# Keys ahead of queries and queries by halves at the entry of the second attention; packed query-key products and a new order of output-factor passes in the solve of the first

**Profile.** One profiled execution on the slowest core, in us unless ns is written; L12 is line 12 of the kernel. 1 busy time (PEld: TensorE's weight loads), 2 busy tenths in 40 slices (PEclk: granted clock), 3 DMA queues, 4 the chain that ended last, 5 costly groups with the idle time before them and its releaser, 6 DMA issues.

```text
span 215.4 us, 3737 instructions; the slowest of 8 cores (211.4 to 215.4 us)
## 1 busy us (share of the span) xinstructions
PE 196.1 (91%) x1307; PEld 130.0 (60%) x1307; DVE 154.5 (72%) x359; ACT 98.2 (46%) x188; POOL 110.4 (51%) x196
## 2 busy tenths in 40 slices
PE   6998999989999998877979999998875999999993
PEld 6737974434798896533223433434322999998992
DVE  5558888995999484639687898877983467863960
ACT  5476201001211054366268887787785553333320
POOL 2522697997599991000156766666473366350000
PEclk9997589999999999699688999999998899999999
DMA  5300000000000000306702811011010700005201
GB/s 134 89 0 3 2 0 0 2 0 3 0 0 0 3 0 0 97 3 182 176 10 56 264 48 32 20 52 50 2 53 2 179 19 0 0 5 122 73 13 38
DMA packets 10994, 9.32 MB, mean 43 GB/s; under 512 B 1328, under 2 KB 9408, under 8 KB 10976
## 3 DMA queue, kind: packets, MB, share of 16 engines
q1 hardware_dynamic: 10688, 8.69, 15.2%
q10 hardware_dynamic: 288, 0.39, 0.8%
HBM read 7.82 MB, written 1.26 MB: 42 GB/s over the span
## 4 chain that ended last, share of the span: by engine, by line
PE 48%; DVE 32%; issue 6%; DMA 6%; ACT 5%; POOL 1%; DVEq 0%; ACTq 0%; SPq 0%; POOLq 0%
PE psum L1615 6%; PE psum L1573 5%; PE psum L1680 4%; DVE sh L1109 4%; DVE sprod L1107 3%; DVE tb L1079 3%; DVE negm L1190 3%; DMA wmod_sb<-wmod 3%; PE psum L1600 3%; PE psum L1644 2%; PE psum L1389 2%; PE psum L1645 2%; PE psum L1646 2%; PE psum L1430 2%; DVE wz L1090 2%
## 5 line engine op out<-in xcount | busy, mean ns | idle before, releaser
L1190 DVE TENSOR_REDUCE negm<-psum 128x1 f32<-128x512 f32 x64 | 41.1, 686 | 9.0 <-PE psum L1573 6.9
L886 ACT ACTIVATE ex<-psum 128x1024 f32<-128x1024 f32 x32 | 32.8, 1024 | 9.9 <-PE psum L1600 9.6
L1644 PE MATMUL psum<-h_hi,w_hi 128*128 128x256 f32 x72 | 26.3, 365 | 0.0
L1573 PE MATMUL psum<-ks,qs 64*128 64x512 bf16 x64 | 22.8, 405 | 1.4 <-ACT ks L871 0.9
L924 ACT ACTIVATE ex<-psum 128x256 f32<-128x256 f32 x36 | 13.7, 382 | 22.5 <-PE psum L1646 22.5
L1293 DVE TENSOR_TENSOR hid<-psum,ex 128x256 f32<-128x256 f32 x36 | 14.7, 422 | 12.5 <-ACT ex L924 12.1
L1615 PE MATMUL psum<-ex,v_ext 128*32 128x256 f32 x256 | 21.3, 406 | 0.0
L1645 PE MATMUL psum<-h_hi,w_lo 128*128 128x256 f32 x72 | 20.8, 289 | 0.0
L1646 PE MATMUL psum<-h_lo,w_hi 128*128 128x256 f32 x72 | 20.7, 288 | 0.0
L1680 PE MATMUL psum<-hid,w_down 128*128 128x256 f32 x72 | 20.5, 382 | 0.1
L720 POOL TENSOR_TENSOR qs<-mrows,qs 128x256 bf16<-128x256 bf16 x16 | 10.7, 668 | 16.6 <-ACT mrows L879 14.7
(11 more groups left out here) (263 smaller groups left out, 405.2 us busy)
## 6 DMA issues: line engine op xcount, KB each, us to landing
w_raw<-w_experts SPq DMA_DIRECT2D x9, 256.0 KB, 2.7
w_down<-w_experts SPq DMA_DIRECT2D x1, 1152.0 KB, 7.4
cb_first<-combine_rows SPq DMA_DIRECT2D x8, 128.0 KB, 3.5
ex<-combine_rows SPq DMA_DIRECT2D x8, 128.0 KB, 3.6
score_rows<-parts SPq DMA_DIRECT2D x2, 240.0 KB, 3.5
qs<-score_rows SPq DMA_DIRECT2D x2, 240.0 KB, 4.2
ks<-score_rows SPq DMA_DIRECT2D x2, 240.0 KB, 4.2
wmod_sb<-wmod ACTq DMA_DIRECT2D x1, 384.0 KB, 5.7
```

The costliest lines, as they stand in the source:

```text
L886: act.activation(ex[:, n % NX], psum[:, 3 + 2 * (n % 2):5 + 2 * (n % 2), :], ACT.Exp, scale=SCALE).then_inc(s_ex, 1)
L1190: dve.tensor_reduce(negm[:, w % 2, i // 2, i % 2:i % 2 + 1], ring_bank(u), AX, ALU.max, negate=True).then_inc(s_rel_dve, 1)
L1573: pe.matmul(dst, qs[head(g), p, tt * P:(tt + 1) * P], ks[head(g), p, :], start=True, stop=True, tile_position=(64 * g, 0)).then_inc(s_ring, 1)
L1644: pe.matmul(dst, w_hi[:, e, columns], rhs_hi, start=start, stop=False, skip_group_check=True)
```

**Old kernel.**

- time, median of 3: 217.62 us (216.72 to 217.81)
- the profiled execution's own time: 217.11 us
- its span on the slowest core (core 7): 215.4 us (cores 211.4 to 215.4)
- PE busy: 196.1 us (91%)
- DVE busy: 154.5 us (72%)
- POOL busy: 110.4 us (51%)
- ACT busy: 98.2 us (46%)
- mean granted TensorE clock of core 7: 0.945

**Task.**

```python
def step(S, inp):                      # gated delta rule, one token
    q_t, k_t, v_t, a_t, b_t = inp
    Sk = jnp.einsum('bhij,bhj->bhi', S, k_t)
    S = a * (S - b * Sk[..., :, None] * k_t[..., None, :]) + b * v_t[..., :, None] * k_t[..., None, :]
    o = jnp.einsum('bhij,bhj->bhi', S, q_t)
    return (S, o)
...
h = rmsnorm(X, norm1_w)                # second half of the block
q = (h @ wq).reshape(B, S, N_HEADS, D_HEAD)
k = (h @ wk).reshape(B, S, N_HEADS, D_HEAD)
v = (h @ wv).reshape(B, S, N_HEADS, D_HEAD)
attn = jax.nn.softmax(jnp.einsum('bshd,bthd->bhst', q, k) * scale, axis=-1)
ctx = jnp.einsum('bhst,bthd->bshd', attn, v).reshape(B, S, d)
X = X + ctx @ wo
h2 = rmsnorm(X, norm2_w).reshape(B * S, d)
...                                     # router, top 2 of 8 experts, shared expert
x = x + gb * out                       # x: (8, 512, 128)
```

**Change tried.** In the solve, the query-key products are made only for pairs with row at or behind column: 36 of the 64 entries of a chunk, packed by column (288 instead of 512 columns for each of 8 components). GpSimd makes them by column over all components instead of by component, TensorE sums them in two groups of columns, and ScalarE packs the mask in 8 small copies. Of the first half's 8 output-factor passes, four now stand behind the transfers three to six (one each) and four behind the last, where before two stood behind the transfers six and seven and six behind the last.

At the entry, the key projection comes first and is split and placed first, in halves of columns ahead of the wait for both halves of the input. The queries' first half is projected, split, placed and stored with it; the second half is projected behind the values, its rest and parts are made in the first turn and its rows are stored and loaded last. Queries of the pairs 0 and 1 are placed by halves (the second halves in the turns 5 and 6), the keys of pair 1 ahead of the first scores. The values leave PSUM in 3 copies instead of 12, two of them at other places in the order. One keep-warm matmul in the first turn is gone.

```diff
-    WARM_SCORES = 1
-    FACTORS_AFTER = (0, 0, 0, 0, 0, 1, 1, 6)
+    FACTORS_AFTER = (0, 0, 1, 1, 1, 1, 0, 4)
+    QK_NEAR = 3
...
-                if i == 0 and w + 1 < PLACED:
+                if i == 0 and 1 < w + 1 < PLACED:
                     steps.append(("place_k", w + 1, 0))
...
                 if i == 1 and w + 1 < PLACED:
                     steps.append(("place_q", w + 1, 0))
+                    if w == 0:
+                        steps.append(("late_part", 0, 0))
+                if i == 1 and 0 <= w - 5 < Q_HALVES:
+                    steps.append(("place_q", w - 5, 1))
+                if i == 3 and w == 0:
+                    steps.append(("values_out", 2, 0))
...
-        order = [("place_q", 0, 0), ("place_k", 0, 0)]
+        placed_first = [("place_k", 0, 0), ("first_q", 0, 0), ("place_k", 1, 0)]
+        order = placed_first + [("late_rest", 0, 0), ("values_out", 1, 0)]
...
+            store(1, 5, 1, 0, True, s_p1, 1, every, s_stored[1])
+            store(0, 0, 3, 0, True, s_p1, 2, soon, s_stored[0])
+            store(1, 3, 2, 0, False, s_p2, 1, every, s_stored[1])
+            store(0, 3, 2, 1, True, s_p2, 2, soon, s_stored[0])
+            store(1, 0, 3, 0, False, s_p3[1], 1, every, s_stored[1])
+            store(0, 5, 1, 2, True, s_p3[0], 1, soon, s_stored[0])
             sp.wait_ge(s_rows_set, 1)
...
+            load(1, every, s_spread[1])
+            load(0, soon, s_spread[0])
...
+            load(0, late, s_spread_late)
...
-            for d in range(DH):
-                pool.tensor_tensor(amp[:, d], q4[:, d].unsqueeze(3).broadcast_to([P, N, C, C]),
-                                   k4[:, d].unsqueeze(2).broadcast_to([P, N, C, C]), ALU.mult).then_inc(s_amp, 1)
+            for j in range(C):
+                pool.tensor_tensor(qkp[:, :, qk_at[j]:qk_at[j + 1]].rearrange("p d (n i) -> p d n i", n=N), q4[:, :, :, j:C],
+                                   k4[:, :, :, j:j + 1].broadcast_to([P, DH, N, C - j]), ALU.mult).then_inc(s_amp, 1)
...
+            act.wait_ge(s_dmq, 1)
+            for j in range(C):
+                act.activation(qk_column(masks, j), dmq[:, :, j:C, j], ACT.Copy).then_inc(s_packed, 1)
             act.wait_ge(s_ams, 1)
-            act.activation(am[:, :, :, :].rearrange("p n i j -> p (n i j)"), bank(3), ACT.Copy).then_inc(s_amc, 1)
+            act.activation(am[:, :], bank(3)[:, 0:QK], ACT.Copy).then_inc(s_amc, 1)
...
+            first_part(1, 1, bank(4), slice(0, T))
+            first_part(2, 0, bank(3)[:, 0:HT], half_of(0))
+            second_part(1, 1, slice(0, T))
+            second_part(2, 0, half_of(0))
+            first_part(3, 0, bank(6)[:, 0:HT], half_of(1))
...
             def values_out(j):
-
-                for tt in range(NT):
-                    pairs = v_ext[:, tt].rearrange("p (j g) c -> p j g c", g=2)[:, j:NP:GP, :, GC * j:GC * j + DH]
-                    dve.tensor_copy(pairs, bank(5).rearrange("p (t j g d) -> p t j g d", t=NT, g=2, d=DH)[:, tt, j:NP:GP]).then_inc(s_v, 1)
+                pairs = v_ext[:, :, :, :].rearrange("p t (j g) c -> p t j g c", g=2)[:, :, j:NP:GP, :, GC * j:GC * j + DH]
+                dve.tensor_copy(pairs, bank(5).rearrange("p (t j g d) -> p t j g d", t=NT, g=2, d=DH)[:, :, j:NP:GP]).then_inc(s_v, 1)
...
+            rest_of(1, 1, bank(4), slice(0, T))
+            rest_of(2, 0, bank(3)[:, 0:HT], half_of(0))
+            third_part(1, 1, slice(0, T))
+            third_part(2, 0, half_of(0))
             dve.wait_ge(s_place, 1 + GP + 2 * len(QPART))
             dve.wait_ge(s_vp, 1)
-            for j in range(GP - 1):
-                values_out(j)
-
-            u = ("place_k", 0, 0)
-            dve.wait_ge(s_ring, place_of[u] + 1)
-            dve.tensor_scalar(ks[head(1), 0, :], ring_bank(u)[head(1)], ones_rows[head(1), 0:1], None, ALU.add).then_inc(s_k0, 1)
-            values_out(GP - 1)
+            values_out(0)
...
             pe.wait_ge(s_vz, 1)
-            for d in range(DH):
-                pe.wait_ge(s_amp, d + 1)
-                last = pe.matmul(bank(3), ident[:, :], amp[:, d].rearrange("p n i j -> p (n i j)"), start=(d == 0), stop=(d == DH - 1), skip_group_check=True)
+            for done, columns in ((QK_NEAR, slice(0, qk_at[QK_NEAR])), (C, slice(qk_at[QK_NEAR], QK))):
+                pe.wait_ge(s_amp, done)
+                for d in range(DH):
+                    last = pe.matmul(bank(3)[:, columns], ident[:, :], qkp[:, d, columns], start=(d == 0), stop=(d == DH - 1), skip_group_check=True)
...
-            pe.wait_ge(s_hTf, 1)
-            pe.wait_ge(s_hTf_dve, 1)
-            for i in range(2):
-                pe.matmul(bank(3 + i), w_attn_sb[:, i, :], hTf[:, :], start=True, stop=True).then_inc(s_qk, 1)
+            for h, rows_out in enumerate((s_hTf, s_hTf_dve)):
+                pe.wait_ge(rows_out, 1)
+                last = pe.matmul(bank(4)[:, half_of(h)], w_attn_sb[:, 1, :], hTf[:, half_of(h)], start=(h == 0), stop=True, skip_group_check=True)
+            last.then_inc(s_qk, 1)
+            pe.matmul(bank(3)[:, 0:HT], w_attn_sb[:, 0, :], hTf[:, half_of(0)], start=True, stop=True).then_inc(s_qk, 1)
             by_token(5, hTf, w_attn_sb[:, 2, :]).then_inc(s_vp, 1)
+            pe.matmul(bank(6)[:, 0:HT], w_attn_sb[:, 0, :], hTf[:, half_of(1)], start=True, stop=True).then_inc(s_qk, 1)
...
+            def first_placements():
+                k0, q0, k1 = (take(u) for u in placed_first)
...
+                pe.wait_ge(s_p3[1], 1)
+                placed_part(k0, 1, 2, 0, every).then_inc(s_ring, 1)
+                pe.wait_ge(s_p3[0], 1)
+                placed_part(q0[:, 0:HT], 0, 2, 0, soon).then_inc(s_ring, 1)
+                placed_part(k1, 1, 2, 1, every).then_inc(s_ring, 1)
...
-                if w == 0 and i == TPH * 2 - 1:
-                    keep_warm(WARM_SCORES, bank(7)[:, 0:HT], oT[:, 0:HT])
```

More of the change, by code:

```diff
@@ L59, in adaln_block @@
     PLACED = 3
+    Q_HALVES = 2
     GP = 3
@@ L187, in adaln_block @@
         s_mask = sem("masks")
+        s_dmq = sem("query_masks")
+        s_packed = sem("query_masks_packed")
         s_place = sem("attention_constants")
@@ L228, in adaln_block @@
             dmq = gb("dmq", [P, N, C, C])
-            am = gb("am", [P, N, C, C])
+            qk_at = [N * sum(C - i for i in range(j)) for j in range(C + 1)]
+            QK = qk_at[C]
+            am = gb("am", [P, QK])
+            masks = gb("masks", [P, QK])
             tmp = gb("tmp", [P, D])
@@ L496, in adaln_block @@
         readers = {"place_q": (s_rel_act, "place_q"), "place_k": (s_rel_act, "place_k"), "maxima": (s_rel_act, "maxima"),
-                   "scores": (s_rel_dve, "scores"), "context": (s_rel_dve, "context"),
+                   "first_q": (s_rel_dve, "first_q"), "scores": (s_rel_dve, "scores"), "context": (s_rel_dve, "context"),
                    "context_rows": (s_rel_act, "context_rows"), "output_projection": (s_rel_dve, "residual"),
@@ L539, in _, with store @@
                 sp.dma_start(w_raw[:, e, :], w_experts[:, e, 0:2 * FF]).then_inc(s_we[e], 16)
-            def store(i, first, n, part, broadcast, ready, value):
+            def store(i, first, n, part, broadcast, ready, value, columns, stored):
                 sp.wait_ge(ready, value)
-                src = parts[PLACED * 2 * DH:P, i, part:part + 1, :] if broadcast else parts[PLACED * 2 * DH:P, i, part:part + n, :]
+                src = parts[PLACED * 2 * DH:P, i, part:part + 1, columns] if broadcast else parts[PLACED * 2 * DH:P, i, part:part + n, columns]
@@ L546, in store @@
                 if broadcast and n > 1:
-                    src = src.broadcast_to([P - PLACED * 2 * DH, n, T])
+                    src = src.broadcast_to([P - PLACED * 2 * DH, n, columns.stop - columns.start])
                 dst = rows_dram[i].rearrange("p g d r t -> (p g d) r t")
[L549 to L553, removed]
@@ L554, in _ @@
-            store(1, 3, 2, 0, False, s_p2, 2)
-            store(0, 5, 1, 2, True, s_p3[0], 1)
-            store(1, 0, 3, 0, False, s_p3[1], 1)
-            sp.wait_ge(s_rows_set, 1)
-            for i in range(2):
[L559 to L562, removed]
+                sp.dma_start(dst[:, first:first + n, columns], src).then_inc(stored, 16)
@@ new lines, in load @@
+            def load(i, columns, loaded):
+                for g in range(2):
+                    dst = (ks if i else qs)[64 * g:64 * g + ROWS, PLACED:NP, columns]
+                    sp.dma_start(dst, rows_dram[i, :, g].rearrange("p d r t -> (d r) p t")[:, :, columns]).then_inc(loaded, 16)
+            every, soon, late = slice(0, T), half_of(0), half_of(1)
+            store(1, 5, 1, 0, True, s_p1, 1, every, s_stored[1])
+            store(0, 0, 3, 0, True, s_p1, 2, soon, s_stored[0])
+            store(1, 3, 2, 0, False, s_p2, 1, every, s_stored[1])
@@ new lines, in _ @@
+            store(0, 3, 2, 1, True, s_p2, 2, soon, s_stored[0])
+            store(1, 0, 3, 0, False, s_p3[1], 1, every, s_stored[1])
```

(102 more changed lines are left out.)

36 lines of the change are left out of this document (21 added, 15 removed).

**Predicted.** It took TensorE's backlog in the solve and a serial chain at the entry as the bounds; gains of 1.2 and 2.7 us, 3.9 us off 217.6 us, led to 213.8 us, 8 times in 10 between 212.0 and 216.2 us.

**Outcome.** Run time went down by 1.4%.

| | before | after |
|---|---|---|
| time, median of 4 | 217.72 us (216.72 to 218.29) | 213.84 us (213.29 to 214.11) |
| ratio, with its 95% interval | | 0.9856 (0.9809 to 0.9903) |
| the profiled execution's own time | 217.11 us | 214.11 us |
| its span on the slowest core | 215.4 us (core 7) | 212.4 us (core 3) |
| mean of the 8 cores' spans | 213.1 us | 210.0 us |

What follows compares the result with a forecast made beforehand.

Steps and rivals of the forecast that it cites:

- The solve, forecast 1.2 us: In the solve: packed sums clear TensorE's backlog, so the last transfer's first half ends near 51.3 us, 1.2 us gained.
- The first maximum, forecast 1.9 us: At the entry: keys first, half the queries and no second ScalarE key copy bring the first maximum 1.9 us forward.
- The second turn, forecast 1.4 us: Before the second turn's maxima: most of VectorE's 2.00 us wait falls, as pair 1's keys are placed already, 1.4 us gained.
- The late placements, forecast 0.6 us: In later turns that TensorE bounds: two placements by halves give back about 0.6 us.
- too much at the entry: Entry of the attention: first maximum, second turn's wait and late placements together gain 2.7 us.
- The way to the other side: Turn 3's row loads late, TensorE at low clock without the warm matmul: 5 us cost, 218.8 us; slower given 0.05.

**Why the prediction was right in its time and wrong in both of its terms.**

The forecast was 213.8 us and the kernel took 213.84 us. That the two agree so closely is luck: the time came out as the sum of a term that was too small and one that was too large, and a part of the mechanism was wrong. (The terms as written take 3.9 us off 217.6 us, which is 213.7 us.)

**Main cause of the outcome.** The largest single piece is the order of the output-factor passes in the solve. Four of the first half's eight passes now stand behind the transfers three to six, where two stood behind six and seven; so none holds up the last transfer any more, and four instead of six stand behind the last. GpSimd's output products, 17.6 us back to back, can only start when the factors are out; they started 54.95 us into the span instead of 56.87 us, and the end of the first attention moved with them. The order alone, on the otherwise unchanged kernel, made it 0.9945 (0.9917 to 0.9973) of its time, and moved the factors 1.77 us forward. The entry of the second attention, the other piece, gives 1.1 us in all.

**The solve, forecast 1.2 us, measured 2.1 us.** Two steps failed. First, the forecast took the first half of the last transfer, from which the state steps start, as what sets the end of the stage, the reading of the states at the segments' ends. It moved by 0.94 us, the factors by 2.12 us, and the segment ends by 2.1 us, in the whole change and with the solve's part alone; with the new order alone they moved by 0.6, 1.77 and 1.8 us. The state steps had room: TensorE began to read out the segment ends 1.5 us behind the last of them in the kernel before, held up by its matmuls on GpSimd's products, and 0.3 us behind it in the changed one. So little is left of that room, and a further gain in the factors would soon meet the state steps. The forecast did name the 2 us earlier start of GpSimd's products, but as something that would not take a gain back; it was the gain. Second, it gave the credit to the packing: shorter sums would clear TensorE's backlog, and the last transfer would come earlier. Packing alone, with the old order, changed nothing: ratio 1.0005 (0.9960 to 1.0050). The forecast's rows leave out that the backlog had ended before the late work. In the kernel before TensorE already waited for VectorE ahead of the sixth transfer, and one of the passes then stood right ahead of the last transfer (core 7):

```profile
46.31 1.98 PE L1430 MATMUL psum<-tb,ident 128*128 128x512 f32 x4 [0.51 <-DVE tb L1079]
...
50.71 0.92 PE L1441 MATMUL psum<-rojections_then_products,ident 128*128 128x448 f32 x2
```

With packing alone the sums took 4.6 us instead of 7.04 us (the forecast had 4.0 us), but the transfers then waited 3.07 us for VectorE in four places, where they had waited 0.65 us in two, and the last one started at 51.43 us as before (51.46 us). TensorE runs its passes in the order of the program; the time freed early was in front of waits, not in front of the work that was late. The Trainium skill, "PSUM — Partial Sum Buffer", section "Engine vs sequencer instructions", says that matmuls start and complete in program order; the trace agrees, since no factor pass slipped into those waits until the order was changed. Beside the new order, packing is worth the rest in the mean, 2.12 us against 1.77 us, and that mostly on cores whose low clock ends late: on three of eight cores the order alone had brought the factors to the same 26.1 us behind the first transfer product as both parts together, and where the low clock (0.50) ended last, 1.2 us behind that product, to 27.1 us. With the order alone TensorE had no wait left between the transfers to make up a late start; with packing it had 0.5 to 0.9 us of them, and all cores show 26.1 us.

**The first maximum, forecast 1.9 us, measured 1.61 us.** Keys first and half the queries held as a mechanism; one copy less on ScalarE did not. Against the normalised input, ScalarE's copy of the first placed keys starts about 1.1 us earlier (4.74 us behind it instead of 5.82 us), and the scores 0.5 us sooner behind that copy, since no half of the keys has to wait on VectorE behind eight copies of values (on core 3 it began at 100.13 us, where ScalarE's half had begun at 99.66 us). The forecast had counted on one key copy instead of two on ScalarE (1.34 us for both). Both are still there, at 1.27 us; the second, of pair 1's keys, was not on the chain before either. How much of the 1.61 us each of the rest gives was not measured apart.

**The second turn, forecast 1.4 us, measured 0.53 us.** This term was read off a disturbed row. VectorE's 2.00 us wait ahead of turn 1 stood on core 7, whose granted clock was 0.50, the level of 1.2 GHz, from 104.1 to 107.5 us (stretch, its us, busy us of PE, PEld, DVE, ACT, POOL, granted clock, DMA share, GB/s):

```profile
104.10:107.50 3.40, 3.16 (x9) 0.84 (x8) 1.40 (x3) 0.69 (x1) 0.82 (x4) 0.50 0.88 190
```

The same wait on core 3 of the same execution, at full clock:

```profile
104.92 1.29 DVE L1190 TENSOR_REDUCE negm<-psum 128x1 f32<-128x512 f32 x2 [0.88 <-PE psum L1573]
```

After the change it is 0.16 us, and the first turn is 0.53 us shorter; a copy of values of 0.28 us that was moved there fills the rest. The keep-warm matmul accounts for the 0.53 us: with it put back into the changed kernel the first turn took 3.37 us again, as before. The forecast's other reason, that the keys of pair 1 are placed already, is none: they were placed ahead of the first scores in the kernel before too. The turn behind takes 2.97 us in both.

**The late placements, forecast 0.6 us, measured 1.03 us.** The second halves of two pairs' queries cost 0.55 and 0.65 us in turns 5 and 6, of which turn 7 returns 0.17 us. Moved to turns 3 and 4, they cost as much there (15.43 us for turns 3 to 7 against 15.37 us). The matmuls take 0.50 us for a placement and stand ahead of the scores that VectorE waits for; that they also hold one of three banks until a copy of 0.38 us is done fits the rows, but wasn't separated.

**The sum.** At full clock the change gains 2.12 us in the solve, 1.61 us up to the first maximum and 0.53 us in turn 0, and gives 1.03 us back: 3.2 us. The ratio of 0.9856 means 3.1 us (2.1 to 4.2 us). The forecast's 3.9 us had 0.9 us too little in the solve and 1.6 us too much at the entry (2.7 us against 1.1 us). The medians, 3.9 us apart, meet it better than its terms deserve. The solve's part alone (0.9936) and the entry's part alone (0.9959) multiply to 0.9895, inside the interval of the whole.

**The way to the other side**, far rows too late for turn 3 and TensorE left at its low clock, did not come. In the changed kernel the last of these rows landed 0.3 to 0.9 us ahead of the first scores of turn 3 on the eight cores, a thin margin; turn 3 took 2.62 us at full clock. In the kernel before they were not always in time; on core 1 TensorE waited for the keys' rows at the start of turn 3, a row that was not among those the forecast rested on:

```profile
110.93 0.37 PE L1573 MATMUL psum<-ks,qs 64*128 64x512 bf16 x1 [0.42 <-DMA ks<-score_rows]
```

A wait of 0.4 to 0.8 us for the keys' rows stood on 4 of 32 cores in the four kernels with the old entry (the kernel before, the solve's part alone, the new order alone, packing alone) and on none of 32 in the four with the new entry (the changed kernel, the entry's part alone, the warm matmul put back, the late placements two turns earlier), which loads the keys' rows first. There the queries' rows land last: on 4 of the 32 cores, none of them of the changed kernel, the first scores of turn 3 began 0.1 us behind that landing, and on two of these (one with the warm matmul put back, one with the late placements earlier) the first eight turns took 0.2 to 0.3 us longer. Nor did the absence of the warm matmul leave TensorE at its low clock: 1 of 8 cores had a low stretch in the turns with it and without it.

**What the clock did.** The four kernels with the new entry show a low stretch in the turns on 4 of 32 cores and one at the start of the experts on 32 of 32; the four with the old entry on 15 of 32 and 20 of 32. In the experts one costs about 1.3 us (33.2 us for the first half against 31.9 us), in the turns 1.1 to 2.2 us of the sum of turns 0 to 7. The saving in the one place and the loss in the other are about equal, so neither explains the gain. The Trainium skill, "TensorE: Matmul & The Clock Gate", section "Terms", puts the penalty at the time spent at reduced rate times the missing share, here an estimate of 1.7 us for 3.4 us at half; the traces show 1.3 us in the experts and 1.1 to 2.2 us in the turns, and the measured value of the stage is the one to use. Why the new entry shifts the stretches was not found: the keep-warm matmul is not the reason, since with it put back they stayed where they were.

**What to carry to other kernels.**

When an engine works in program order and has a backlog, ask where the freed time lands before crediting a shortened piece: if a wait for another engine lies between it and the late work, the shortened piece buys nothing. Here 2.5 us less of work gained nothing, and moving passes of unchanged size gained 1.77 us. Look for a wait that already stands between the backlog and the late work: the one of 0.51 us ahead of the sixth transfer told it before any run. When two chains run beside each other, note for each what its consumer waits for; here the back-to-back products behind the factors, not the state steps, carried the end, and the 1.5 us between the last state step and its readout showed it. Read waits for a sum from a core whose granted clock is full there, and compare the same turn on several cores first.

**What the runs showed that I had not expected.**

- Apart from clock stretches and waits for loads, the turns repeat between cores and kernels to 0.01 us (turns 8 to 15: 3.98, 2.40, 3.96, 3.61, 3.34, 5.04, 3.56, 2.86 us in all of them), so a single trace resolves 0.1 us in a stage where three rounds of timing resolve 1 us in the whole.
- From output factors to segment ends all 8 kernels took 19.45 to 19.47 us in the mean of the cores, whatever had moved ahead.
- Packing bought evenness, not speed: with the new order alone the distance from the first transfer product to the first transfer out was 23.6 us on three cores and up to 24.6 us on the one whose low clock (0.50) lasted longest, to 1.2 us behind the first transfer product; with packing as well it was 23.6 us on all 8 cores, in each of the four kernels that had both.
